# Softmax operations of sparse graph attention issued per pair of tiles, with value sums one step later

### What does this kernel compute?

```python
mask = adj + eye(n)
q, k, v = heads(h @ Wq.T + bq), heads(h @ Wk.T + bk), heads(h @ Wv.T + bv)
scores = einsum('nhd,mhd->hnm', q, k) / sqrt(32)
attn = softmax(where(mask == 0, -1e9, scores))
h1 = layer_norm(h + ctx(attn, v) @ Wo.T + bo, ln1_g, ln1_b)
ff = relu(h1 @ W1.T + b1) @ W2.T + b2
out = layer_norm(h1 + ff, ln2_g, ln2_b)
```

### Which lines change?

Two neighbouring tiles 2i and 2i+1 share one score tensor and one call each of the clamp by degree, the maximum, the subtraction, the exponential, the sum of the weights, the reciprocal and the scaling. Both tiles then use the slot count of the larger one in these small operations; gathers and the wide operations keep each tile's own count. The value sum of tile n moves from step n+1 to step n+2, behind the scores of tile n+2, and everything after it gets a lag one step longer; the gathers' steps are worked out anew. Within a step, list making now stands behind the value sum. Lists are kept in the order in which tiles are worked on. The diff is cut to its core.

```diff
-        free = ring_after[n] + 1
-        step = max(n - 4, min(n - 2, free + (free >= 4 and free % 2 == 0)), LISTED[group_of[n]])
+        free = ring_after[n] + 2
+        step = max(n - 4, min(n - 1, free + (free >= 5 and free % 2 == 1)), LISTED[group_of[n]])
-        score = sb("score", [P, S + 1, H])
-        below = [sb(f"below{b}", [P, S + 1, H]) for b in range(2)]
-        weight = [sb(f"weight{b}", [P, S + 1, H]) for b in range(2)]
+        score = [sb(f"score{b}", [P, 2, S + 1, H]) for b in range(2)]
+        def pair_slots(i):
+            return max(cap[2 * i], cap[2 * i + 1]) + 1
...
 GpSimd:
-                if (w := half_of(n, 5, NW)) is not None:
+                if (w := half_of(n, 6, NW)) is not None:
                     inverse_root(w)
 ScalarE:
-                if exists(n - 1):
-                    weigh(n - 1)
-                if exists(n - 2):
-                    copy_att(n - 2)
+                if exists(n - 2) and n % 2 == 0:
+                    weigh((n - 2) // 2)
+                if exists(n - 3):
+                    copy_att(n - 3)
 VectorE:
+            def hold_scores(i, scored):
+                c = pair_slots(i)
+                pair = score[i % 2][:, :, 0:c, :]
+                slots = score[i % 2][:, :, 1:c, :]
+                after(scored)
+                dve.wait_ge(held_ready, group_of[2 * i] + 1)
+                link(nc.vector.tensor_tensor(slots, slots, held_to[:, 2 * i:2 * i + 2, 0:c - 1].unsqueeze(3)
+                                             .to_broadcast([P, 2, c - 1, H]), ALU.min))
+                link(nc.vector.tensor_reduce(top[:, :, :], pair.rearrange("p t c h -> p t h c"), AX.X, ALU.max))
+                nc.vector.tensor_tensor(pair, pair, top[:, :, :].unsqueeze(2).to_broadcast([P, 2, c, H]), ALU.subtract)\
+                    .then_inc(below_ready, 1)
+            def share_weights(i):
+                w = score[i % 2][:, :, 0:pair_slots(i), :]
+                dve.wait_ge(weights_ready, i + 1)
+                link(nc.vector.tensor_reduce(den[:, :, :], w.rearrange("p t c h -> p t h c"), AX.X, ALU.add))
+                link(nc.vector.reciprocal(den[:, :, :], den[:, :, :]))
+                link(nc.vector.tensor_tensor(w, w, den[:, :, :].unsqueeze(2).to_broadcast([P, 2, pair_slots(i), H]), ALU.mult))
...
                 if exists(n):
-                    score_rows(n)
+                    scored = score_rows(n)
+                    if n % 2:
+                        hold_scores(n // 2, scored)
+                for u, k in outs_at(n):
+                    gain_out(u, k)
+                if exists(n - 2):
+                    if n % 2 == 0:
+                        share_weights(n // 2 - 1)
+                    sum_values(n - 2)
                 for t in listed_in(n):
                     end = list_rows(t)
...
-                for u, k in outs_at(n):
-                    gain_out(u, k)
-                if exists(n - 1):
-                    sum_values(n - 1)
 TensorE:
-                if exists(n - 2):
-                    turn_ctx(n - 2)
+                if exists(n - 3):
+                    turn_ctx(n - 3)
-                if (u := half_of(n, 7, NU)) is not None:
+                if (u := half_of(n, 8, NU)) is not None:
                     for f in range(KF // 2):
                         ff1(u, f)
```

More of the change, by code:

```diff
@@ L54, in graph_attention_kernel @@
              (3, 5, 10, 9, 7, 4, 11, 0, 2, 1, 6, 8))
-    sorted_at = [FIRST[g] + s for g in range(NG) for s in ORDER[g]]
     group_of = [g for g in range(NG) for s in ORDER[g]]
@@ L86, in graph_attention_kernel @@
     JSTEP = [range(T * a // TG, T * (a + 1) // TG) for a in range(TG)]
-    STEPS = T + 15
+    STEPS = T + 16
     FLAG_STEP = 20
-    FF_STEP = 7
+    FF_STEP = 8
     CASTS = (4,) * 4 + (3, 2, 3, 3, 2, 3, 2, 3, 3)
@@ L101, in graph_attention_kernel @@
     sort_step = {list_step[FIRST[g] + SIZE[g] - 2]: g for g in range(1, NG)}
-    LATE_UNIT = next(u for u in range(NU) if 2 * u + 8 >= max(sort_step) + 3)
+    LATE_UNIT = next(u for u in range(NU) if 2 * u + 9 >= max(sort_step) + 3)
     def halves_cast(n):
@@ L164, in graph_attention_kernel @@
         slots_of = sb("slots_of", [P, T])
+        tile_no = sb("tile_no", [P, T])
         neg_half = sb("neg_half", [P, 2 * UNIT])
@@ L203, in graph_attention_kernel @@
         ring = sb("ring", [P, RU, 2 * D])
-        score = sb("score", [P, S + 1, H])
-        below = [sb(f"below{b}", [P, S + 1, H]) for b in range(2)]
-        weight = [sb(f"weight{b}", [P, S + 1, H]) for b in range(2)]
-        top = sb("top", [P, H])
-        den = sb("den", [P, H])
+        score = [sb(f"score{b}", [P, 2, S + 1, H]) for b in range(2)]
+        top = sb("top", [P, 2, H])
+        den = sb("den", [P, 2, H])
         ctx_sb = [sb(f"ctx{b}", [P, D]) for b in range(2)]
@@ L329, in outs_at @@
         def outs_at(n):
-            return [(u, k) for k in range(UNIT) if (u := half_of(n, 13 + k, NU)) is not None]
+            return [(u, k) for k in range(UNIT) if (u := half_of(n, 14 + k, NU)) is not None]
         SC = 512
@@ L348, in graph_attention_kernel @@
         d_junk = ring_flat[:, N + 2816:N + 2816 + P]
-        d_den, d_max, d_shift, d_inv, d_free = (den[:, c:c + 1] for c in range(5))
+        d_den, d_max, d_shift, d_inv, d_free = (den[:, 0, c:c + 1] for c in range(5))
         d_h, d_y = h_sb[:, 0, 0, :], y_sb[:, 0, 0, :]
@@ L533, in _ @@
             filled(nc.gpsimd.memset(neg_half[:, :], -0.5))
+            for n in range(T):
+                filled(nc.gpsimd.memset(tile_no[:, n:n + 1], float(ORDER[group_of[n]][n - FIRST[group_of[n]]])))
             nc.gpsimd.memset(slots_of[:, :], 0.0).then_inc(consts_made, 1)
@@ L539, in gather @@
             def gather(n):
-                s, u, c = sorted_at[n], ring_at[n], cap[n]
+                u, c = ring_at[n], cap[n]
                 pool.wait_ge(rec_made, group_of[n] + 1)
@@ L544, in gather @@
                 pool.indirect_dma_start(ring[:, u:u + 2, :].rearrange("p u n -> p (u n)"), None, rec_dram,
-                                        bass.IndirectOffsetOnAxis(rec[:, s, S:S + 1], 0),
+                                        bass.IndirectOffsetOnAxis(rec[:, n, S:S + 1], 0),
                                         bounds_check=N - 1, oob_is_err=False).then_inc(rows_in[n % GB], 16)
@@ L548, in gather @@
                     pool.indirect_dma_start(ring[:, u + 2 + i, :], None, kv_rows,
-                                            bass.IndirectOffsetOnAxis(rec[:, s, i:i + 1], 0),
+                                            bass.IndirectOffsetOnAxis(rec[:, n, i:i + 1], 0),
                                             bounds_check=2 * N - 1, oob_is_err=False).then_inc(rows_in[n % GB], 16)
@@ L563, in scatter @@
                 pool.wait_ge(out_ready, n + 1)
-                pool.indirect_dma_start(out, bass.IndirectOffsetOnAxis(rec[:, sorted_at[n], S:S + 1], 0), y_sb[:, u % YB, k, :],
+                pool.indirect_dma_start(out, bass.IndirectOffsetOnAxis(rec[:, n, S:S + 1], 0), y_sb[:, u % YB, k, :],
                                         None, bounds_check=N - 1, oob_is_err=False).then_inc(y_out[u % YB * UNIT + k], 16)
-            for g in range(NG):
-                for s in range(SIZE[g]):
-                    nc.gpsimd.memset(slots_of[:, FIRST[g] + s:FIRST[g] + s + 1], float(SLOTS[g][s])).then_inc(slots_made, 1)
+            for n in range(T):
+                nc.gpsimd.memset(slots_of[:, n:n + 1], float(cap[n])).then_inc(slots_made, 1)
             for b in range(JB):
@@ L612, in keep_x, with weigh @@
                 nc.scalar.activation(x_res[:, n % 4, :], ring[:, ring_at[n], D:2 * D], ACT.Copy).then_inc(x_kept, 1)
[L614 to L618, removed]
+            def weigh(i):
+                act.wait_ge(below_ready, i + 1)
+                pair = score[i % 2][:, :, 0:pair_slots(i), :]
+                nc.scalar.activation(pair, pair, ACT.Exp, scale=SCALE).then_inc(weights_ready, 1)
             def copy_att(n):
@@ L686, in _ @@
                         cast(i)
+                if exists(n - 4):
+                    square_h(n - 4)
                 if exists(n):
                     keep_x(n)
-                if exists(n - 3):
-                    square_h(n - 3)
-                w = half_of(n, 6, NW)
+                w = half_of(n, 7, NW)
                 if w is not None and w < NU:
@@ L696, in _ @@
                         cast(i)
-                if (u := half_of(n, 7, NU)) is not None:
+                if (u := half_of(n, 8, NU)) is not None:
                     for f in range(KF):
                         relu(u, f)
-                if (u := half_of(n, 8, NU)) is not None:
+                if (u := half_of(n, 9, NU)) is not None:
                     keep_y(u, 0)
@@ L872, in rank_rows @@
                 link(nc.vector.tensor_copy(place_of[:, :, 0:z], rank_p[:, :, 0:z]))
-                link(nc.vector.tensor_tensor(in_tile[:, 0:z, 0:z], slot_no[:, 0:z].unsqueeze(1).to_broadcast([P, z, z]),
```

(34 more changed lines are left out.)

### What did one profiled run look like?

How to read it: one execution, slowest core, us unless ns; L and a number is a source line. 1 busy time by engine, 2 the same in 40 slices (tenths; PEclk the granted TensorE clock), 3 DMA queues, 4 the chain that set the end, 5 groups by cost and what they waited for, 6 DMA issues and landing times.

```text
span 684.1 us, 8198 instructions
## 1 busy us (share of the span) xinstructions
PE 493.0 (72%) x2289; PEld 386.8 (57%) x2289; DVE 483.8 (71%) x1149; ACT 320.7 (47%) x673; POOL 357.6 (52%) x373
## 2 busy tenths in 40 slices
PE   3999799453444356777598686988988477999990
PEld 1556456252333244665487475766777356878880
DVE  7552665646678889978977999899947499971121
ACT  1524233313656435665476342556554253565641
POOL 6321121307741444885277257888888788831113
PEclk9999999867587666998799898999999787999996
DMA  7999999999999866867394133446455334400001
GB/s 239 370 397 405 349 381 407 392 357 349 419 417 417 325 220 264 311 239 279 146 336 123 49 97 102 143 129 181 134 166 152 92 119 130 127 26 16 16 17 46
DMA packets 56319, 151.95 MB, mean 222 GB/s; under 512 B 15132, under 2 KB 30236, under 8 KB 48080
## 3 DMA queue, kind: packets, MB, share of 16 engines
q1 hardware_dynamic: 36368, 96.24, 37.3%
q0 software_dynamic: 19904, 55.16, 25.2%
HBM read 141.32 MB, written 20.97 MB: 237 GB/s over the span
## 4 chain that ended last, share of the span: by engine, by line
DVE 42%; PE 22%; DMA 15%; issue 8%; POOL 6%; ACT 3%; SPq 3%; POOLq 0%; DVEq 0%; ACTq 0%
DMA adj_i_sb<-in_adj 8%; DVE ring L950 6%; DVE score L951 6%; DVE ring L970 6%; PE bank L1242 5%; PE bank L1229 5%; DVE ring L974 5%; POOL ring L548 4%; PE bank L1146 3%; PE bank L1128 3%; DMA y_sb<-in_x 3%; DVE ring L775 2%; PE bank L1130 2%; DMA uT<-in_x 1%; DMA rec_scratch<-uT 1%
## 5 line engine op out<-in xcount | busy, mean ns | idle before, releaser
L548 POOL DMA_INDIRECT ring<-rec_scratch,rec x172 | 219.3, 1275 | 52.4 <-issue 52.1
L602 ACT ACTIVATE adj_b_sb<-adj_i_sb 128x2048 bf16<-128x2048 int32 x64 | 122.0, 1907 | 135.0 <-DMA adj_i_sb<-in_adj 120.6
L1242 PE MATMUL bank<-w_sb,uT 128*128 128x256 f32 x512 | 127.3, 406 | 3.5 <-ACT uT L676 2.8
L1229 PE MATMUL bank<-h1T,w_sb 128*128 128x256 f32 x512 | 123.8, 395 | 8.1 <-ACT uT L676 8.1
L1242 PEld LDWEIGHTS bank<-w_sb,uT 128*128 128x128 f32 x512 | 102.5, 205 | 20.7 <-ACT uT L676 5.0
L1229 PEld LDWEIGHTS bank<-h1T,w_sb 128*128 128x128 f32 x512 | 99.9, 199 | 25.1 <-issue 11.4
L1146 PE MATMUL bank<-adj_b_sb,bit_diag 128*128 128x256 bf16 x512 | 79.0, 318 | 16.1 <-DVE adj_b_sb L791 12.8
L676 ACT ACTIVATE uT<-bank,b_sb 128x256 f32<-128x256 f32 x128 | 58.4, 474 | 57.1 <-PE bank L1229 57.1
L1128 PE MATMUL bank<-early,ring 128*128 128x512 f32 x128 | 64.1, 625 | 21.0 <-DMA early<-in_bv 11.7
L1202 PE MATMUL bank<-ident,ctx 128*128 128x128 f32 x64 | 16.2, 342 | 86.2 <-DVE ctx L978 86.2
L1146 PEld LDWEIGHTS bank<-adj_b_sb,bit_diag 128*128 128x128 bf16 x512 | 58.0, 114 | 33.2 <-issue 11.8
(11 more groups left out here) (135 smaller groups left out, 702.9 us busy)
## 6 DMA issues: line engine op xcount, KB each, us to landing
adj_i_sb<-in_adj SPq DMA_DIRECT2D x64, 1024.0 KB, 8.9
rec_scratch<-y_sb SPq DMA_DIRECT2D x12, 512.0 KB, 8.2
rec_scratch<-uT SPq DMA_DIRECT2D x10, 512.0 KB, 8.4
rec_scratch<-ring SPq DMA_DIRECT2D x10, 512.0 KB, 8.6
ring<-in_xT SPq DMA_DIRECT2D x32, 128.0 KB, 8.2
ring<-rec_scratch,rec POOLq DMA_INDIRECT x204, 4.5
y_sb<-in_x SPq DMA_DIRECT2D x12, 128.0 KB, 8.7
uT<-in_x SPq DMA_DIRECT2D x10, 128.0 KB, 8.5
```

Of the source, the lines that this page charges most:

```text
L548: pool.indirect_dma_start(ring[:, u + 2 + i, :], None, kv_rows, bass.IndirectOffsetOnAxis(rec[:, s, i:i + 1], 0), bounds_check=2 * N - 1, ...
L602: nc.scalar.activation(adj_b_sb[:, i % BB, :], adj_i_sb[:, i % AB, :], ACT.Square, accum_out=row_sum[:, t, half:half + 1]).then_inc(adj_ca ...
L1229: ins = nc.tensor.matmul(ff1_ps_at(u, f), w1_sb[:, k, f * P:(f + 1) * P], h1T[:, k, :], start=k == 0, stop=k == KD - 1)
L1242: nc.tensor.matmul(ff2_bank(u, i)[:, 0:D], uT[:, f, i * P:(i + 1) * P], w2_sb[:, f, :], start=f == 0, stop=False)
```

### What were the times without the change?

| what | value |
|---|---|
| time, median of 3 | 686.03 us (685.64 to 687.82) |
| profiled execution, its own time | 685.81 us |
| its span | 684.1 us |
| mean granted TensorE clock | 0.872 of full speed |
| busy PE, DVE, ACT, POOL | 493.0, 483.8, 320.7, 357.6 us |
| DVE idle for the inverse root on POOL (L1004 <- L558), from 270 us on | 24.0 us in 3 waits |
| DVE busy in 350 to 450, 450 to 520, 520 to 600, 600 to 640 us | 86.76, 58.45, 65.55, 15.67 us |
| POOL busy in the same stretches | 65.46, 57.69, 65.81, 11.62 us |
| PE busy in the same stretches | 81.72, 58.47, 59.52, 38.55 us |

### What happened to the run time?

Slower: a run takes 4.8% more time than it did.

The kernel after takes 719.62 us (median of 4 runs, 717.24 to 724.41) against 686.85 us before (4 runs). The ratio is 1.0475, with a 95% interval of 1.0413 to 1.0538: slower by 4.8%. The forecast was 692 us, with a range of 678 to 702 us. The profiled execution took 721.55 us, and its span is 719.8 us, 35.7 us longer than the span before.

The account below looks back on a forecast made before the run. The prediction took GpSimd to set the pace from 420 us, followed by a TensorE-bound tail. It summed 686 + 2 (GpSimd's run late) + 6 (tail late) = 694 us, less 2 for idle time: 692 us, range 678 to 702.

Parts of the forecast that it names:

- The pairing saves VectorE about 13 us: Small operations on VectorE: six per pair instead of six per tile, estimated 0.85 us saved a pair, 13 us over 16 pairs.
- GpSimd sets the pace from tile 18's gather on, so savings behind it do not count: From 420 us, GpSimd's queue keeps its gathers, roots and scatters; VectorE's savings there shrink its idle time, not the span.
- Tile 29's sum moves behind tile 31's scores, which costs 6 us at the end: At the end, tile 29's sum starts near 601 us instead of 594.57, 6 us late, and the TensorE-bound tail moves too.
- GpSimd's unbroken run begins 2 us late: Near 420 us: later ring space, set against VectorE's savings before then, starts GpSimd's unbroken run about 2 us late.
- Idle time before 420 us may swallow 2 us: Before 420 us: idle time may swallow some of the added delay, so 2 us come off 694 us, giving 692 us.
- its gathers start 4 us later: Tile 9, 16 slots, already waited for 2.7 us: ring space kept one more tile's scoring starts its gathers about 4 us later.
- The other way that it named: Before 420 us VectorE, not ring space, sets the tiles; its savings outweigh the tail's loss: about 678 us; chance faster 0.28.

### Why the direction was right and the size was wrong

The main cause of the measured outcome: the value sum of a tile, moved one tile's scoring back, frees the tile's place in the gather ring later, so that the gathers of the large tiles and all that follows them start late. The kernel before, with its ring freed one tile later and nothing else changed but the gathers' steps to suit, took 717.26 us against 686.92 us: 30 us, where the whole change costs 33 us. In that kernel tile 9's scores end 13.3 us late and tile 31's 29.2 us late, in the changed kernel 16.1 and 26.9 us. The changed kernel with single instead of paired small operations took 726.05 us, so the pairing gave about 6 us back. What is shown is that a later release by itself is enough for such a loss. That undoing it gives the time back is not shown: the one order that was put back did not do so, as is told below.

- *The pairing saves VectorE about 13 us.* It saves 9.9 us of busy time (483.8 to 473.9 us), and 6.4 us of the kernel's time. The term was somewhat too large. The Trainium skill, page "Perfetto Trace Analysis", section "Optimizing Scalar/DVE Operations", says that grouping can improve throughput if the engine is saturated. In this case VectorE was 71% busy, and part of what it saved was idle time: with single operations tile 18's gather starts at 447.5 us, with pairs at 448.5 us.
- *GpSimd sets the pace from tile 18's gather on, so savings behind it do not count.* This held for the run's length: from tile 18's first gather to tile 31's it was 167.6 us before and is 169.0 us after, while VectorE's busy time between that gather and tile 29's sum fell from 149.1 to 142.5 us.
- *Tile 29's sum moves behind tile 31's scores, which costs 6 us at the end.* This held. From tile 31's first gather to the end of tile 29's sum, 11.2 us became 17.8 us, 6.6 us more, and the tail behind it stayed at 85 us.
- *GpSimd's unbroken run begins 2 us late.* This is the step that failed: it began 28.0 us late (420.5 to 448.5 us). The stretches 28.0 + 1.5 + 6.6 us, with a tail 0.3 us shorter, make up the span's 35.7 us, so this one term holds the miss.
- *Idle time before 420 us may swallow 2 us.* It swallowed nothing; idle time grew. From 225 us to tile 18's gather, VectorE's waits of 0.9 us or more sum to 16 us before and 39 us after.

How the 28 us came about can be read from the two traces; their shares are accounting, not a test. About 13 us are the wait of tile 9, with 16 slots, for its rows (2.69 to 15.92 us). The prediction had its gathers start 4 us later; they started 20 us later, because tile 5's sum ended 14.4 us later and the inverse root ahead of the gather waited 5.7 us more for a variance behind list making. About 12 us are waits for TensorE's work on the sorted lists: 3.66, 5.57 and 5.90 us where there were 1.44, 1.56 and none, since a value sum no longer stood between asking and taking. Waits for casts and smaller ones are about 2 us shorter, and about 5 us are VectorE's own work, the scores of tile 16 and the value sum left over from tile 9's wait, less the pairing's savings.

The prediction followed one dependency, ring space, at one tile, and treated the rest of the queues as if their waits would stay. The other way that it named, VectorE's savings bringing GpSimd's run forward for a time of about 678 us, is refuted: tile 18's gather began later than before in every kernel measured, at 437.6 us or later against 420.5 us.

What stays open is how the 28 us divide among the gates. With the sum put ahead of the scores again the kernel took 718.71 us, but it also lost 11 us ahead of tile 2's scores, where the kernel after had lost 2 us; with the gathers' steps made earlier too, 716.47 us; with group 2's lists taken behind the sum, 722.23 us. Each removed its own wait or part of it, and another took its place: with the early steps tile 9's wait for rows went from 15.9 us to none, and waits for inverse roots rose from 17.4 to 43.8 us. The longer lags of the norms and the feed-forward part were not tested by themselves: with single operations lags, order and release together cost 39 us, 9 us more than the later release in the old order. A larger ring, which would test the release directly in the changed kernel, was not tried. Nor is the pairing free at the old lag: with the old lags and pairs the kernel took 702.99 us, 16 us more than before. It was 12 us behind by tile 2's scores, where VectorE waited 6.25 us for a pair's exponential that stood behind casts on ScalarE in the step in which it was wanted.

### What carries over to other kernels?

When a consumer moves back in an engine's order, ask first which buffer its end frees, who waits for that buffer, and how long that one's work takes: here one tile's delay on VectorE turned into 30 us, because a gather of 16 slots takes over 20 us on GpSimd and starts only then. Then look at what the moved work used to cover; a long operation between a request to another engine and the taking of its answer hides that answer's time. Savings on a 71% busy engine, about 10 us here, weigh little against either.

### What did the runs show of the hardware?

GpSimd issues one gather of 128 rows each 1.3 us (1.00 us busy and 0.30 us between two), so a tile with 16 slots, with 17 gathers, holds its queue for 24 to 27 us; now and then one issue took 2 to 5 us (5.41 us at 397 us in the kernel after). All that shares the queue waits so long, or makes the gathers wait: with the sum ahead of the scores and the gathers queued as soon as their ring space came free, an inverse root of 0.7 us followed such a tile, and VectorE waited 7.7 us for it. VectorE's subtraction took 207, 293 and 442 ns for 48, 128 and 272 elements a partition, so most of the cost of a small one does not depend on its size. The Trainium skill, page "VectorE: DVE Perf Modes", section "The TRN2 errata", gives (N+151)/0.96 ns for an fp32 tensor_tensor add; an estimate from it is 207, 291 and 441 ns, and the traces agree.
